# Layer 2's attention masks written over the diagonal blocks alone, with the unmasked block as a product of its own

## The chip, the cores and the metric

The kernel runs on one core of a Trainium2 chip. The metric is the device time of one execution in microseconds (us); the kernel before was timed three times. TensorE (PE in the profile, PEld its weight loads), VectorE (DVE), ScalarE (ACT), GpSimd (POOL) and SyncE (SP, which issues the transfers) run side by side and meet at semaphores.

## The reference

Sixteen images pass through an edge filter, a class token is put in front, and two attention layers and a mixture of experts follow:

```python
edge = abs_edges.sum(axis=1) / 2                        # (16, 256, 256)
h = concatenate([cls_tok, edge], axis=1)                # 257 tokens of width 256
# layer 1: 16 heads of 16, window 128
allowed = (j <= i) & (i - j < WINDOW)
scores = where(allowed, scores, -1e30); attn = softmax(scores); out = attn @ V
# layer 2: rope, 16 query heads, 4 key heads, plain causal mask
scores = where(tril(ones), scores, finfo.min); probs = softmax(scores)
# experts: top 2 of 8, silu(h @ w1.T) * (h @ w3.T) @ w2
```

With 257 tokens an image has the class token and two tiles of 128 tokens. For layer 2 the causal mask over two tiles has three blocks: queries of tile 0 on keys of tile 0 (diagonal), queries of tile 1 on keys of tile 0 (all allowed, so the mask there is zero), queries of tile 1 on keys of tile 1 (diagonal).

## The kernel before, in words

The image phase takes 32 "units" of work, 16 images in each of two layers (`a` is 0 for layer 1 and 1 for layer 2), and each unit has 8 pairs of heads. After it an expert phase (L1216 to L1241) runs over sorted tokens. Each engine goes through the same hand-written order of stages (`run`, L304), in which the stages of several units are mixed. In a run of 8 pairs `now` is the unit whose transposed scores are made, `then` the next unit, and runs of layer 1 and layer 2 alternate. For each pair p the order on TensorE is: a scores stage `s` (of `now` pairs 4 to 7 while p < 4, of `then` pairs 0 to 3 afterwards); at even p the products with the values `pv` and the turned maxima `mt`; a side stage; the transposed scores `st{p}` of `now`; another side stage (projections, transposes, the edge filter).

A scores stage (`scores`, L1033) has a near part and a far part. Near: one mask product over both heads (identity by `mask_s`, 260 columns, L1044), then a product of 130 columns for each head (L1048). Far: for each of two heads a mask product of 258 columns in layer 2 (256 in layer 1, `SKIP`), L1054, and a product of the same width, L1055. VectorE takes maxima from both parts (L1462, L1466).

A transposed stage (`scores_T`, L1097) has for each of two heads a mask product of 384 columns (L1106), a product of 256 columns with the keys of tile 0 as weights (L1107), and one of 128 columns with the keys of tile 1 as weights (L1109). ScalarE takes the exponential of both heads (L832), and both `pv` of that pair and the next `st` wait for it. The masks are bf16; queries and keys are 4-byte.

The bytes that `st` needs from the maxima go from ScalarE by a transfer issued on SP (`qst<-mT`).

Of the kernel before, what the change touches and what calls it, by code (L numbers as in the profile page):

```python
# [7 lines left out]
P = 128  # L8
# [21 lines left out]
QC = P + 2  # L30
SC = QC + 2 * P + 2
KC = 2 * P + 2
TC = 3 * P
# [64 lines left out]
def vit_tower(nc, x, cls_tok, scharr, wqkv1, wout1, ln1, ln2, wqkv2, wo2, gate, w13, w2,  # L98
# [13 lines left out]
    def sem(name):  # L112
        if name not in sems:
            sems[name] = root.enter_context(nc.semaphore(name))
        return sems[name]

    def sb(ctx, name, shape, dt=F32):
        return ctx.enter_context(nc.sbuf_tensor(name, shape, dt))

    with root:  # L120
# [9 lines left out]
        bank = [unit[n // 2][:, n % 2] for n in range(4)]  # L130
# [6 lines left out]
        identb = sb(A, "identb", [P, P], BF16)  # L137
        mask_s = sb(A, "mask_s", [P, 2, SC], BF16)
        mask_t = sb(A, "mask_t", [P, 2, TC], BF16)
# [55 lines left out]
        for s in range(2):  # L195
# [14 lines left out]
            if s == 0:  # L210
                qst = [sb(A, "qst0", [P, NH, 2 * P], F32R)]
                kst = [sb(A, "kst0", [P, NH, KC], F32R)]
# [27 lines left out]
        start = sb(M, "start", [P, NE])  # L240
# [170 lines left out]
        def head_at(n):  # L411

            return n // 2 + n % 2 * PAIRS

        def stack(i, s, a):

            return 0 if (at[0] is last and i * 2 + s == B - 1) else a

        def key_place(n, a):

            return (n, head_at(n) // (NH // NKV))[a]
# [11 lines left out]
        def order_of(i, s, a):  # L433

            if isinstance(i, int):
                n = i * 2 + s
                return min(2 * n + 2, 2 * B - 1) if a else max(2 * n - 1, 0)
            return i * 4 + (2 * s + 2 if a else 2 * s - 1)
# [10 lines left out]
        def wait_met(eng, which, value):  # L449

            if not (isinstance(value, int) and value <= 0):
                eng.wait_ge(which, value)
# [478 lines left out]
        def _(pe):  # L931
# [101 lines left out]
            def scores(i, s, a, p):  # L1033

                units = order_of(i, s, a) * PAIRS
                if (i, s, a, p) == (0, 1, 0, 0):
                    pe.wait_ge(sem("qhead00"), 16 * 5)
                    pe.wait_ge(sem("khead00"), 16 * 4)
                elif p == (PAIRS // 2 if (i, s, a) == (0, 1, 0) else 0):
                    pe.wait_ge(sem(f"qst{a}{s}"), 16 * 5 * (i + 1))  # L1040
                    pe.wait_ge(sem(f"kst{a}{s}"), 16 * 4 * (i + 1))
                near, skip, held = bank[4], SKIP[a], stack(i, s, a)
                wait_met(pe, sem("max"), 2 * (units + p) - 1)
                pe.matmul(near[:, 0:2 * QC].rearrange("p (u c) -> p u c", u=2), identb[:],  # L1044
                          mask_s[:, a, 0:QC].unsqueeze(1).broadcast_to([P, 2, QC]), start=True, stop=False)
                for u in range(2):
                    n = 2 * p + u
                    ins = pe.matmul(near[:, u * QC:(u + 1) * QC], qst[held][:, n, 0:P],  # L1048
                                    kst[held][:, key_place(n, a), 0:QC], start=False, stop=(u == 1))
                ins.then_inc(sem("s"), 1)  # L1050
                wait_met(pe, sem("max"), 2 * (units + p))
                for u in range(2):
                    n = 2 * p + u
                    pe.matmul(bank[u][:, skip:KC], identb[:], mask_s[:, a, QC + skip:SC], start=True, stop=False)  # L1054
                    ins = pe.matmul(bank[u][:, skip:KC], qst[held][:, n, P:2 * P], kst[held][:, key_place(n, a), skip:KC],  # L1055
                                    start=False, stop=True)
                ins.then_inc(sem("s"), 1)

# [38 lines left out]
            def scores_T(i, s, a, p):  # L1097

                units, held = order_of(i, s, a) * PAIRS, stack(i, s, a)
                if p % 2 == 0:  # L1100
                    pe.wait_ge(sem(f"mrow{a}{s}{p // 2 % 2}"), 16 * QUADS * i + 32 * (p // 4 + 1))
                wait_met(pe, sem("exp"), units + p)
                for u in range(2):
                    n = 2 * p + u
                    o = bank[2 + u]
                    pe.matmul(o[:, 0:TC], identb[:], mask_t[:, a], start=True, stop=False)  # L1106
                    pe.matmul(o[:, 0:2 * P], kst[held][:, key_place(n, a), 2:P + 2], qst[held][:, n],  # L1107
                              start=False, stop=False)
                    ins = pe.matmul(o[:, 2 * P:TC], kst[held][:, key_place(n, a), P + 2:KC], qst[held][:, n, P:2 * P],  # L1109
                                    start=False, stop=True)  # L1110
                ins.then_inc(sem("st"), 1)
# [85 lines left out]
            for a in range(2):  # L1197
                share[f"o{a + 1}"] = lambda i, s, a=a: sums_turned(i, s, a)
                for n in range(QUADS):
                    share[f"mt{n}{a}"] = lambda i, s, a=a, n=n: maxima_T(i, s, a, n)  # L1200
                    share[f"pv{n}{a}"] = lambda i, s, a=a, n=n: values(i, s, a, n)
                for n in range(PAIRS):
                    share[f"s{n}{a}"] = lambda i, s, a=a, n=n: scores(i, s, a, n)
                    share[f"st{n}{a}"] = lambda i, s, a=a, n=n: scores_T(i, s, a, n)
# [601 lines left out]
```

## Time and profile before

| what | value |
|---|---|
| runs | 1543.42, 1545.49, 1546.62 us; median 1545.49 |
| the profiled execution | 1546.01 us, its span 1544.1 us |
| TensorE busy, its weight loads | 1323.9 us (86%) x9511, 1067.9 us (69%) x9512 |
| VectorE, ScalarE, GpSimd busy | 882.9, 552.5, 378.3 us |
| image phase, steady part | about 180 to 1017 us of the span |
| expert phase | from about 1140 us |

The profile is of one execution. Busy times count an instruction from its start to its end; TensorE's matmuls overlap each other, so their durations do not add up to elapsed time, and the distance between the starts of two matmuls is the better measure of what one costs.

### The profile page before, as it was taken

The page shows a single profiled execution, that of the slowest core. Times are in us where ns is not written, and L with a number is a line of the kernel's source. Part 1 is how long each engine was busy: PE and PEld are TensorE (multiplying, and loading weights), DVE is VectorE, ACT ScalarE, POOL GpSimd, SP SyncE. Part 2 cuts the span into 40 slices and gives each one's busy share as a digit, 9 for nine tenths or more (in the row PEclk, how much of TensorE's full clock was granted, in tenths as well). Part 3 has the DMA queues.
Part 4 walks back from the last instruction along what each step waited for, and adds up shares of the span by engine and source line. Part 5 has one row for each costly group of instructions (what it writes and reads, how often), then busy time and mean ns, then how long its engine had stood idle before and what let it go on. Part 6 is the DMA issues. An engine that isn't in the chain of part 4 may idle for free.

```text
span 1544.1 us, 28943 instructions
## 1 busy us (share of the span) xinstructions
PE 1323.9 (86%) x9511; PEld 1067.9 (69%) x9512; DVE 882.9 (57%) x3145; ACT 552.5 (36%) x997; POOL 378.3 (24%) x537
## 2 busy tenths in 40 slices
PE   0577799999999999999899999865279999999994
PEld 0465678777777777777777777654158888888883
DVE  4246577777777777777776776734823333333331
ACT  1133244444444444444444444323422222222221
POOL 6001012122122122123122222211213333333332
PEclk9799899999999999999999999967579999999997
DMA  3331524524524524534444433223442222322224
GB/s 124 83 98 50 145 82 117 161 66 131 159 64 128 161 71 121 158 82 120 120 120 120 117 97 104 76 53 113 180 144 48 48 48 49 52 50 48 48 48 130
DMA packets 73863, 151.92 MB, mean 98 GB/s; under 512 B 12299, under 2 KB 51900, under 8 KB 70236
## 3 DMA queue, kind: packets, MB, share of 16 engines
q1 hardware_dynamic: 60078, 131.77, 29.6%
q0 software_dynamic: 13680, 18.77, 7.1%
q8 instruction: 64, 1.05, 0.3%
q14 instruction: 41, 0.34, 0.1%
HBM read 96.99 MB, written 55.33 MB: 99 GB/s over the span
## 4 chain that ended last, share of the span: by engine, by line
PE 63%; DMA 11%; DVE 9%; SPq 5%; ACT 4%; issue 4%; POOL 2%; POOLq 0%; DVEq 0%; ACTq 0%
PE bank L1226 6%; PE unit L1226 6%; PE unit L1106 5%; DMA qst<-mT 4%; PE bank L1082 4%; PE bank L997 4%; PE bank L1029 4%; PE bank L1019 4%; PE unit L1241 3%; PE bank L1241 3%; ACT prob L832 3%; PE unit L1107 3%; DMA qd<-qhl 3%; PE bank L1119 3%; SPq L548 2%
## 5 line engine op out<-in xcount | busy, mean ns | idle before, releaser
L832 ACT ACTIVATE prob<-unit 128x768 f32<-128x768 f32 x256 | 207.8, 812 | 207.4 <-PE unit L1109 201.4
L1107 PE MATMUL unit<-qst,kst 128*128 128x256 f32 x512 | 201.8, 423 | 0.0
L1106 PE MATMUL unit<-mask_t,identb 128*128 128x384 bf16 x512 | 173.2, 338 | 28.4 <-DMA qst<-mT 24.1
L1466 DVE TENSOR_REDUCE mx<-unit 128x2 f32<-128x512 f32 (+1 forms) x256 | 175.4, 685 | 3.4 <-PE unit L1055 2.5
L1055 PE MATMUL unit<-kst,qst 128*128 128x256 f32 (+1 forms) x512 | 159.0, 369 | 0.0
L1054 PE MATMUL unit<-mask_s,identb 128*128 128x256 bf16 (+1 forms) x512 | 138.1, 289 | 4.7 <-DVE mx L1466 4.3
L1461 DVE COPY scls<-bank 128x2 f32<-128x2 f32 x256 | 39.8, 155 | 152.3 <-PE bank L1048 150.3
L443 POOL TENSOR_TENSOR idle<-small 128x1 f32<-128x1 f32 x159 | 30.2, 190 | 388.2 <-DMA acc<-yo,orow 169.6
L1082 PE MATMUL bank<-prob,v 128*17 128x256 f32 (+1 forms) x2048 | 110.6, 334 | 12.9 <-ACT prob L832 6.3
L765 POOL DMA_INDIRECT acc<-yo,orow x72 | 112.7, 1565 | 11.8 <-issue 2.5
L1109 PE MATMUL unit<-qst,kst 128*128 128x128 f32 x512 | 115.1, 225 | 0.0
L1048 PE MATMUL bank<-kst,qst 128*128 128x130 f32 x512 | 109.5, 296 | 0.0
L1107 PEld LDWEIGHTS unit<-qst,kst 128*128 128x128 f32 x512 | 102.8, 201 | 7.1 <-issue 3.4
L1462 DVE TENSOR_REDUCE mx<-bank 128x2 f32<-128x260 f32 x256 | 107.0, 418 | 0.0
L1055 PEld LDWEIGHTS unit<-kst,qst 128*128 128x128 f32 x512 | 105.4, 206 | 0.0
L1226 PE MATMUL unit<-w13h,xT 128*128 x288 | 100.6, 411 | 1.1 <-DVE xT L1718 1.1
L1226 PE MATMUL bank<-w13h,xT 128*128 x288 | 100.4, 410 | 0.2
L1109 PEld LDWEIGHTS unit<-qst,kst 128*128 128x128 f32 x512 | 99.5, 194 | 0.0
L1723 DVE TENSOR_TENSOR sg<-sg,bank 128x512 f32<-128x512 f32 x36 | 24.8, 688 | 124.6 <-ACT sg L910 124.6
L1723 DVE TENSOR_TENSOR sg<-sg,unit 128x512 f32<-128x512 f32 x36 | 24.8, 688 | 120.5 <-ACT sg L910 120.5
L814 ACT ACTIVATE mT<-bank 8x256 f32<-8x256 f32 x128 | 47.0, 367 | 123.7 <-PE bank L1065 123.7
L1082 PEld LDWEIGHTS bank<-prob,v 128*17 128x17 f32 x2048 | 47.5, 97 | 60.7 <-ACT prob L832 25.7
(269 smaller groups left out, 2972.1 us busy)
## 6 DMA issues: line engine op xcount, KB each, us to landing
qst<-qd SPq DMA_DIRECT2D x124, 256.0 KB
qd<-qhl SPq DMA_DIRECT2D x32, 512.0 KB, 2.9
kst<-kd SPq DMA_DIRECT2D x60, 258.0 KB, 5.5
xin<-in_x SPq DMA_DIRECT2D x32, 384.0 KB, 6.7
xt<-hs SPq DMA_DIRECT2D x72, 132.0 KB, 2.1
kd<-khl SPq DMA_DIRECT2D x16, 516.0 KB, 3.9
w13l<-in_w SPq DMA_DIRECT2D x8, 1024.0 KB, 12.9
kst<-kd SPq DMA_DIRECT2D x64, 64.5 KB, 3.0
```

The source lines that it names most:

```text
L765: pool.indirect_dma_start(out=acc, in_=yo[n][:], in_offset=None, compute_op=ALU.add, out_offset=bass.IndirectOffsetOnAxis(ap=orow[n][:, 0: ...
L832: act.activation(prob[p % 4][:], unit[1][:, :, 0:TC], ACT.Exp).then_inc(sem("exp"), 1)
L1048: ins = pe.matmul(near[:, u * QC:(u + 1) * QC], qst[held][:, n, 0:P], kst[held][:, key_place(n, a), 0:QC], start=False, stop=(u == 1))
L1054: pe.matmul(bank[u][:, skip:KC], identb[:], mask_s[:, a, QC + skip:SC], start=True, stop=False)
L1055: ins = pe.matmul(bank[u][:, skip:KC], qst[held][:, n, P:2 * P], kst[held][:, key_place(n, a), skip:KC], start=False, stop=True)
L1082: ins = pe.matmul(bank[5][32 * j:32 * j + HD + 1, c + t * P:c + 2 * P], z.v[a][:, t, h // rep], w[:, t * 2 * P:2 * P + t * P], start=(t == ...
L1106: pe.matmul(o[:, 0:TC], identb[:], mask_t[:, a], start=True, stop=False)
L1107: pe.matmul(o[:, 0:2 * P], kst[held][:, key_place(n, a), 2:P + 2], qst[held][:, n], start=False, stop=False)
L1109: ins = pe.matmul(o[:, 2 * P:TC], kst[held][:, key_place(n, a), P + 2:KC], qst[held][:, n, P:2 * P], start=False, stop=True)
L1226: ins = pe.matmul(bank[2 + 2 * n + half][:], xT[n][:, part, k * P:(k + 1) * P], w[:, bass.ds(e, 1), k, half * FFN:(half + 1) * FFN], start ...
L1462: dve.tensor_reduce(z.mx[:, 0, heads], near, AX.X, ALU.max).then_inc(sem("max"), 1)
L1466: dve.tensor_reduce(z.mx[:, 1, heads], far[:, :, skip:KC], AX.X, ALU.max).then_inc(sem("max"), 1)
```

## The change

In layer 2 the far part masks only the last 128 of its 258 columns; the first 130 (class token and tile 0) get a product of their own, and the last 128 another. The transposed stage masks blocks 0 and 2 of its three blocks of 128 (one product with a strided pattern, 256 columns), and the product of 256 columns becomes two of 128 with the same weights. Layer 1 keeps its shapes.

```diff
-                    pe.matmul(bank[u][:, skip:KC], identb[:], mask_s[:, a, QC + skip:SC], start=True, stop=False)
-                    ins = pe.matmul(bank[u][:, skip:KC], qst[held][:, n, P:2 * P], kst[held][:, key_place(n, a), skip:KC],
+                    masked = (skip, QC)[a]
+                    pe.matmul(bank[u][:, masked:KC], identb[:], mask_s[:, a, QC + masked:SC], start=True, stop=False)
+                    if a == 1:
+                        pe.matmul(bank[u][:, 0:masked], qst[held][:, n, P:2 * P], kst[held][:, key_place(n, a), 0:masked],
+                                  start=False, stop=False)
+                    ins = pe.matmul(bank[u][:, masked:KC], qst[held][:, n, P:2 * P], kst[held][:, key_place(n, a), masked:KC],
                                     start=False, stop=True)
...
-                    pe.matmul(o[:, 0:TC], identb[:], mask_t[:, a], start=True, stop=False)
-                    pe.matmul(o[:, 0:2 * P], kst[held][:, key_place(n, a), 2:P + 2], qst[held][:, n],
-                              start=False, stop=False)
+                    blocks = slice(0, 3, 1 + a)
+                    pe.matmul(o[:, 0:TC].rearrange("p (b c) -> p b c", b=3)[:, blocks], identb[:],
+                              mask_t[:, a].rearrange("p (b c) -> p b c", b=3)[:, blocks], start=True, stop=False)
+                    for b in range(0, 2, 2 - a):
+                        width = (2 * P, P)[a]
+                        pe.matmul(o[:, b * P:b * P + width], kst[held][:, key_place(n, a), 2:P + 2],
+                                  qst[held][:, n, b * P:b * P + width], start=False, stop=False)
```

## Rows read from the trace of the kernel before

**Rows 1.** The profile's page: span, busy time, 40 slices; PEclk is the granted clock.
```profile
span 1544.1 us, 28943 instructions
PE 1323.9 (86%) x9511; PEld 1067.9 (69%) x9512; DVE 882.9 (57%) x3145; ACT 552.5 (36%) x997; POOL 378.3 (24%) x537
PE   0577799999999999999899999865279999999994
DVE  4246577777777777777776776734823333333331
PEclk9799899999999999999999999967579999999997
```

**Rows 2.** Busy time by stretch of the span, us and instruction counts, with granted clock.
```profile
180.00:1017.00 837.00, 782.56 (x6709) 636.14 (x6707) 611.48 (x2218) 371.23 (x661) 181.86 (x256) 1.00 0.40 111
1017.00:1140.00 123.00, 58.56 (x336) 44.74 (x337) 58.53 (x178) 35.62 (x48) 19.31 (x23) 0.60 0.41 147
```

**Rows 3.** The chain that ended last, shares by engine and by line.
```profile
PE 63%; DMA 11%; DVE 9%; SPq 5%; ACT 4%; issue 4%; POOL 2%; POOLq 0%; DVEq 0%; ACTq 0%
```

**Rows 4.** PE's groups by shape, whole span: busy, mean ns, idle before.
```profile
L1107 PE MATMUL unit<-qst,kst 128*128 128x256 f32 x512 | 201.8, 423 | 0.0
L1055 PE MATMUL unit<-kst,qst 128*128 128x258 f32 x256 | 80.0, 371 | 0.0
L1054 PE MATMUL unit<-mask_s,identb 128*128 128x258 bf16 x256 | 69.5, 290 | 2.6 <-DVE mx L1466 2.6
```

**Rows 5.** PE's instructions in order of time: start, us, then what.
```profile
706.54 0.33 PE L1106 MATMUL unit<-mask_t,identb 128*128 128x384 bf16 x1
706.57 0.42 PE L1107 MATMUL unit<-qst,kst 128*128 128x256 f32 x1
706.83 0.22 PE L1109 MATMUL unit<-qst,kst 128*128 128x128 f32 x1
706.89 0.34 PE L1106 MATMUL unit<-mask_t,identb 128*128 128x384 bf16 x1
...
707.24 0.28 PE L1044 MATMUL bank<-mask_s,identb 128*128 128x260 bf16 x1
707.28 0.42 PE L1048 MATMUL bank<-kst,qst 128*128 128x130 f32 x2
707.54 0.28 PE L1054 MATMUL unit<-mask_s,identb 128*128 128x258 bf16 x1
707.58 0.36 PE L1055 MATMUL unit<-kst,qst 128*128 128x258 f32 x1
707.79 0.28 PE L1054 MATMUL unit<-mask_s,identb 128*128 128x258 bf16 x1
```

**Rows 6.** The weight loads beside them.
```profile
707.24 0.31 PEld L1048 LDWEIGHTS bank<-kst,qst 128*128 128x128 f32 x2
707.54 0.20 PEld L1055 LDWEIGHTS unit<-kst,qst 128*128 128x128 f32 x1
```

**Rows 7.** Matmuls and weight loads where neighbours share their weights, in order of time.
```profile
642.37 0.10 PEld L1171 LDWEIGHTS bank<-pick,prefix 128*128 128x128 bf16 x1
642.37 0.18 PE L1171 MATMUL bank<-pick,prefix 128*128 128x8 bf16 x1
642.38 0.10 PEld L1174 LDWEIGHTS bank<-pick,prefix 128*128 128x128 bf16 x1
642.41 0.17 PE L1174 MATMUL bank<-pick,prefix 128*128 128x8 bf16 x1
```

**Rows 8.** Last far product of a layer-2 scores stage and what follows it on PE.
```profile
640.19 0.36 PE L1055 MATMUL unit<-kst,qst 128*128 128x258 f32 x1
640.66 0.41 PE L1082 MATMUL bank<-prob,v 128*17 128x256 f32 x4
...
643.08 0.36 PE L1055 MATMUL unit<-kst,qst 128*128 128x258 f32 x1
643.43 0.34 PE L1106 MATMUL unit<-mask_t,identb 128*128 128x384 bf16 x1
...
646.50 0.36 PE L1055 MATMUL unit<-kst,qst 128*128 128x258 f32 x1
646.79 0.41 PE L1082 MATMUL bank<-prob,v 128*17 128x256 f32 x4
...
656.84 0.36 PE L1055 MATMUL unit<-kst,qst 128*128 128x258 f32 x1
657.04 0.34 PE L1106 MATMUL unit<-mask_t,identb 128*128 128x384 bf16 x1
```

**Rows 9.** Last transposed product of pair 2 in a layer-2 unit, and what follows.
```profile
595.26 0.22 PE L1109 MATMUL unit<-qst,kst 128*128 128x128 f32 x1
595.48 1.99 PE L1029 MATMUL bank<-w_out,yT 128*128 128x256 f32 x8
```

**Rows 10.** PE's waits, whole span: us in total, times, longest.
```profile
PE unit L1106 <- DMA qst<-mT: 24.1, 16, 4.7
PE bank L1065 <- DVE khl L1449: 8.8, 13, 0.7
```

## The prediction, written before the changed kernel was run

> **What bounds the kernel now.** I read the page first. TensorE is busy in nearly every slice of the image phase and VectorE in seven tenths of it [rows 1]; by stretches, the steady image phase of 837 us has 783 us of busy TensorE at the full granted clock, against 611 us of VectorE and 371 us of ScalarE [rows 2]. The chain that ended last runs through TensorE for 63% of the span, with VectorE at 9% and ScalarE at 4% [rows 3]. So extra time in TensorE's stream is mostly paid, except where TensorE then waits for something that the extra work does not delay. The groups by shape say how much the change touches [rows 4]: 256 far halves of layer 2 (L1054 and L1055 at 258 columns), and half of the 512 transposed halves (L1107 counts both layers), 256 again.
>
> **What a matmul costs here.** Durations overlap, so I use starts [rows 5]. A transposed half (one head: 384, 256 and 128 columns) goes from 706.54 to 706.89, 0.35 us for 768 columns. A far half (258 and 258 columns) goes from 707.54 to 707.79, 0.25 us for 516 columns. The difference is 252 columns in 0.10 us, about 2.4 columns per ns, the higher of the two clock levels; what remains is about 0.035 us for three matmuls in one and for two in the other, some 12 ns each (I take 12). 4-byte and bf16 columns stream alike.
>
> The near part in the same rows does not fit this. It has 260, 130 and 130 columns, 520 in all, so 0.217 + 3 x 0.012 = 0.253 us, but takes 0.30 (707.24 to 707.54). The 0.045 us come from a weight load. The two 4-byte loads of L1048 take 0.31 us together, one such load takes 0.20 [rows 6]: the second is 0.11 behind the first. A load overlaps the matmul before it. Behind 260 columns (0.12) it is hidden; behind 130 columns (0.066) it is not, and the step becomes 0.11. So a matmul's step is the larger of columns/2.4 + 12 ns and the load of the next weights, 110 ns where these are 128 columns of 4 bytes and below 66 ns where they are the bf16 identity. Checked: near 120 + 110 + 66 = 296 ns (row: 0.30); far half 120 + 120 = 240 (0.25); transposed half 172 + 119 + 66 = 357 (0.35).
>
> **The change part by part.**
>
> Every new product brings its own load. Where neighbours share their weights today (L1171 and the first L1174 both load the same prefix tile) each matmul still has one [rows 7]. So 512 matmuls and 512 loads are added: one in each of 256 + 256 halves.
>
> Far half after: mask 128 columns, then the load for the 130-column product is no longer hidden: 110; the product of 130 columns before another load: 110; the last of 128 columns before the identity: 66. Sum 286 against 240, +46; against the row's 245 to 250 it is about +40. I take +45 ns. 256 of them are 11.5 us.
>
> Transposed half after: mask 256 columns 119 (this hides one load), two products of 128 columns, each followed by a 4-byte load, 110 + 110, last 66. Sum 405 against 357, +48; the rows' rounding allows up to +54. I take +50 ns. 256 of them are 12.8 us. The masks save 130 x 256 + 128 x 256 columns, 27.5 us at 2.4 columns per ns, and these are in the sums already: the far mask's saving is largely lost because it was what hid a load. The strided pattern of the mask I cost at nothing: the mask product of L1044 writes two heads from a repeated pattern and keeps the step of its columns [rows 5]. VectorE and ScalarE read the same shapes as before.
>
> The Trainium skill has a rule that speaks the other way ("TensorE: Matmul & The Clock Gate", section "Back-to-back issue gap"): a stream of load and matmul pairs at 128 columns runs at about 81 ns per matmul. By it the far half would be 66 + 2 x 81 = 228 ns and the transposed half 347 ns, each 10 to 12 ns less than now; the L1048 rows, at 0.11, disagree.
>
> **What of it is paid.** The transposed stage is followed by ScalarE's exponential, which starts when the stage ends, so a longer stage moves everything behind it. One of a unit's eight (pair 2) is followed by a wait for yT: 0.22 us from L1109 to L1029 [rows 9], where the following step is 0.06 in [rows 5]. Its 0.16 absorbs the stage's 0.10, 16 times: 12.8 - 1.6 = 11.2 us.
>
> The far part lies between a transposed stage and the next use of its exponentials, so a wait for these takes it up. Of the eight scores stages of a layer-2 unit, three wait there: pairs 2 and 6 reach L1082 0.47 us after the last far product (row 640.66) where 0.29 is the step without a wait (646.79), and pair 3 reaches L1106 after 0.35 (643.43) where 0.20 is the step (657.04) [rows 8]. Waits of 0.15 to 0.18 us hold the stage's 0.09 whole. Pair 0 is followed by a wait of TensorE on VectorE (13 times, 8.8 us in total [rows 10]) which goes back to VectorE's maxima; VectorE starts with the near part, unchanged, so I take half as absorbed. That leaves 4.5 of 8: 11.5 x 4.5/8 = 6.5 us. The long waits for the maxima's transfer (24.1 us, 16 times [rows 10]) stand in layer-1 units at pair 2, and between their turned maxima and that wait lies no layer-2 work: they take up nothing.
>
> Sum: 11.2 + 6.5 = +17.7 us. The profiled execution took 1546.01 us around its span of 1544.1, half a us above the median of 1545.49. On the median: 1563.2, I say **1563 us**.
>
> **Bounds.** Above: +54 and +50 ns per half, all paid, 13.8 + 12.8 = 26.6 us, 1572. Below: +48 ns per transposed half, 7/8 paid, and all of the far part absorbed, 10.8 us, 1556. The step of 110 ns is nearest to the L1048 rows, the same kind and size of operands, so I keep to it.
>
> **The rivals.**
>
> Loads fully or mostly overlapped (faster). The near part's 0.11 could come from its two heads sharing one bank or changing weights of a kind that the new products don't. If the step x behind a short product were less, the far half is 66 + 2x and the transposed half 119 + 2x + 66. They break even at x = 87 and 86 ns; only below that does the kernel gain. With loads fully hidden (x = 66) each half saves some 40 ns: 256 x 40 x (7/8 + 4.5/8) = 14.7 us, 1531. Against it: every 4-byte load of 128 columns that has another behind it shows 0.11. Chance 5%. The skill's 81 ns, named above, belongs to this case and would give about 1541.
>
> Same weights, no second load (faster). The new pairs of products share their weights, so one load could serve both. The transposed half would be 119 + 66 + 66 + 66 = 317, the far half 110 + 66 + 66 = 242, so 256 x 40 x 7/8 = 9 us less, 1536.5. [Rows 7] speak against it. 2%. The skill names the principle ("TensorE: Matmul & The Clock Gate", section "Step-by-step: what each phase is for"): weights can be loaded once and used by many matmuls; here it stands with the program, and the trace shows a load per matmul.
>
> Hidden in waits (little slower, or the same). TensorE is free for 54 of 837 us, in stretches; if the transfers and VectorE, not TensorE, set the pace of a unit more often than I found, they take up much of it. Half of 17.7 gives 1554; 7%, of which 2 points within the noise.
>
> All paid and more (slower). The exponentials come later, so VectorE's side stages bunch and TensorE waits anew where it now just makes it: 1573 and above. 5%.
>
> My forecast: 81%.
>
> **How the numbers follow.** Range 1555 to 1572: the two bounds, widened by 1 us below for the spread of 3 us between runs. It holds the forecast's 81% and a part of the "hidden" case. About 0.2% (3 us) is what a measurement can tell from no change. Faster is 5 + 2 = 7%, same 2%, slower 91%.
>
> **What would show it.** Counts of 10023 matmuls and as many loads. In the far part of layer 2, a half of about 0.29 us from mask to mask instead of 0.25; a transposed half of 0.40 instead of 0.35; layer 1's halves unchanged. The wait of L1082 behind pairs 2 and 6 shrinks from 0.18 to 0.09, and the idle time that ACT's exponential ends on TensorE falls. The steady image phase grows by about 16 us, the expert phase by nothing. I am wrong if the halves do not grow (the load is hidden or not issued), or if they do and the span grows by much less (more waits than I counted) or by more than 27 us.

## The result, and the profile after

The changed kernel takes 1565.41 us (median of 4 runs, 1563.38 to 1567.85) against 1544.85 for the kernel before (1543.42 to 1546.62). The ratio is 1.0125, 95% interval 1.0104 to 1.0145, so it is 16 to 22 us slower. The forecast was 1563, range 1555 to 1572. Every median, ratio and span below is of fast runs; one run of the kernel with each mask behind its own product, 2602.97 us, belongs to a slower state and is left out.

The page of the kernel after, to be read beside [rows 1]:

```profile
span 1564.0 us, 29967 instructions
PE 1353.4 (87%) x10023; PEld 1112.1 (71%) x10024; DVE 883.6 (56%) x3145; ACT 552.9 (35%) x997; POOL 378.6 (24%) x537
```

Its chain that ended last, beside [rows 3]:

```profile
PE 68%; DMA 9%; DVE 8%; SPq 4%; issue 4%; ACT 3%; POOL 2%; POOLq 0%; DVEq 0%; ACTq 0%
```

TensorE has 512 more matmuls and 512 more weight loads, and the other engines have the same work. Its share of the chain rises from 63 to 68%, and the shares of transfers, VectorE and ScalarE fall, as they would if TensorE's longer stream ran into some of their waits. The growth lies in the image phase: of the span's last 404 us, the expert phase, TensorE is busy for 381.3 us after and 381.5 before.

TensorE's order of time after, at the place that answers to [rows 5] (start, duration, then what; `x2` counts two instructions in a row):

```profile
720.58 0.28 PE L1111 MATMUL unit<-mask_t,identb 128*128 128x256 bf16 x1
720.62 0.42 PE L1115 MATMUL unit<-qst,kst 128*128 128x128 f32 x2
...
720.99 0.28 PE L1044 MATMUL bank<-mask_s,identb 128*128 128x260 bf16 x1
...
721.29 0.23 PE L1055 MATMUL unit<-mask_s,identb 128*128 128x128 bf16 x1
721.33 0.30 PE L1057 MATMUL unit<-kst,qst 128*128 128x130 f32 x1
721.47 0.27 PE L1059 MATMUL unit<-kst,qst 128*128 128x128 f32 x1
721.59 0.23 PE L1055 MATMUL unit<-mask_s,identb 128*128 128x128 bf16 x1
```

A transposed half goes from 720.58 to 720.99, 0.41 us for 640 columns, where it was 0.35 for 768. A far half goes from 721.29 to 721.59, 0.30 us for 386 columns, where it was 0.25 for 516. Fewer columns, more time. The near part (720.99 to 721.29) is 0.30 as before. Over all stages of layer 2 the medians say the same: from its start to the next instruction a transposed stage of two halves takes 0.81 us instead of 0.70, and a far part 0.69 instead of 0.58.

TensorE's waits after, over the whole span, beside [rows 10]:

```profile
PE unit L1111 <- DMA qst<-mT: 21.0, 15, 4.2
PE bank L1069 <- DVE khl L1457: 8.8, 13, 0.7
```

The wait for the maxima's transfer has fallen from 24.1 to 21.0 us; the other is unchanged. The first figure scatters, however: in the profiles of the other kernels below that are not faster than the one before it lies anywhere from 18.4 to 25.6 us, so the fall alone shows little.

### The profile page after: what moved, and what is told of

Its sections match the earlier page's. It is cut to its first block, busy times and chain, and to the rows that moved or that the text cites. A ratio compares the mean times of both kernels' runs of the same rounds, so it can differ in the third digit from the quotient of the medians.

```text
span 1564.0 us, 29967 instructions
## 1 busy us (share of the span) xinstructions
PE 1353.4 (87%) x10023; PEld 1112.1 (71%) x10024; DVE 883.6 (56%) x3145; ACT 552.9 (35%) x997; POOL 378.6 (24%) x537
## 3 DMA queue, kind: packets, MB, share of 16 engines
q8 instruction: 68, 1.11, 0.3%
## 4 chain that ended last, share of the span: by engine, by line
PE 68%; DMA 9%; DVE 8%; SPq 4%; issue 4%; ACT 3%; POOL 2%; POOLq 0%; DVEq 0%; ACTq 0%
PE bank L1234 6%; PE unit L1234 6%; PE bank L1086 5%; PE unit L1111 4%; PE unit L1115 4%; PE bank L997 4%; PE bank L1029 4%; PE bank L1019 4%; DMA qst<-mT 4%; PE unit L1249 3%; PE bank L1249 3%; PE unit L1059 3%; PE bank L1127 3%; PE unit L1117 2%; PE unit L1055 2%
## 5 line engine op out<-in xcount | busy, mean ns | idle before, releaser
L1115 PE MATMUL unit<-qst,kst 128*128 128x128 f32 (+1 forms) x768 | 211.2, 341 | 0.0
L1111 PE MATMUL unit<-mask_t,identb 128*128 128x384 bf16 (+1 forms) x512 | 160.4, 313 | 25.3 <-DMA qst<-mT 21.0
L1059 PE MATMUL unit<-kst,qst 128*128 128x256 f32 (+1 forms) x512 | 150.8, 324 | 0.0
L1115 PEld LDWEIGHTS unit<-qst,kst 128*128 128x128 f32 x768 | 135.1, 204 | 7.2 <-issue 3.4
L1055 PE MATMUL unit<-mask_s,identb 128*128 128x256 bf16 (+1 forms) x512 | 128.9, 261 | 4.9 <-DVE mx L1474 4.5
L1117 PE MATMUL unit<-qst,kst 128*128 128x128 f32 x512 | 130.7, 255 | 0.0
L1117 PEld LDWEIGHTS unit<-qst,kst 128*128 128x128 f32 x512 | 101.3, 198 | 0.0
L1044 PE MATMUL bank<-mask_s,identb 128*128 128x260 bf16 x256 | 73.7, 288 | 18.0 <-DMA kst<-kd 13.7
## 6 DMA issues: line engine op xcount, KB each, us to landing
w13l<-in_w SPq DMA_DIRECT2D x8, 1024.0 KB, 12.5
```

The costliest lines, as they stand in the source:

```text
L1055: pe.matmul(bank[u][:, masked:KC], identb[:], mask_s[:, a, QC + masked:SC], start=True, stop=False)
L1059: ins = pe.matmul(bank[u][:, masked:KC], qst[held][:, n, P:2 * P], kst[held][:, key_place(n, a), masked:KC], start=False, stop=True)
L1111: pe.matmul(o[:, 0:TC].rearrange("p (b c) -> p b c", b=3)[:, blocks], identb[:], mask_t[:, a].rearrange("p (b c) -> p b c", b=3)[:, blocks ...
L1115: pe.matmul(o[:, b * P:b * P + width], kst[held][:, key_place(n, a), 2:P + 2], qst[held][:, n, b * P:b * P + width], start=False, stop=False)
```

## The experiments

All were timed in five rounds against the kernel before, in groups of four that shared its runs (its medians were 1547.18, 1549.21 and 1546.16 us, with single runs from 1540 to 1556). Only the ratios are compared; microseconds are ratios times that median, unless something else is said.

The spans of the profiles are of one execution each, and one long wait can move them: at the same place in the same image TensorE waited 2.82 us for the maxima's transfer before, 1.79 after and 1.65 with the transposed stage alone changed. So a second measure stands beside the times: the length of one image in TensorE's stream, from the first transposed stage of one layer-1 unit to that of the next layer-1 unit, less the same image's length in the kernel before (58.57 us in the median). The table has the median over the 13 images of the steady part.

| kernel | growth of the median image, us | measured time, us |
|---|---|---|
| whole change, and once more | 1.26, 1.17 | +19.3, +20.4 |
| far part alone | 0.59 | +7.7 |
| transposed stage alone | 0.62 | +6.7 |
| far part split, mask wide | 0.55 | +5.6 |
| cheap load | 0.23 | +1.1 |
| far part, pairs 2, 3, 6 | 0.03 | -1.1 |
| far part, the other five | 0.58 | +9.7 |
| transposed stage, pairs 1, 2 | 0.05 | +4.2 |
| products first, masks last | -0.79 | -11.6 |
| the same, transposed stage alone | -0.66 | -12.1 |
| the same, far part alone | -0.27 | -6.7 |
| products first, each mask behind its own | -0.37 | -4.3 |

Each experiment is told below, most often with the lines that it changes; `...` marks what is left out of a code cut.

**One place at a time.** First the far part alone, the transposed stage as before:

```diff
-                    pe.matmul(bank[u][:, skip:KC], identb[:], mask_s[:, a, QC + skip:SC], start=True, stop=False)
+                    masked = (skip, QC)[a]
+                    pe.matmul(bank[u][:, masked:KC], identb[:], mask_s[:, a, QC + masked:SC], start=True, stop=False)
+                    if a == 1:
+                        pe.matmul(bank[u][:, 0:masked], qst..., kst[..., 0:masked], start=False, stop=False)
...                      (the last product, of columns masked to KC)
```

> Only the far part of the scores is changed (narrow mask, two products); the transposed stage is as before. Theory (a 4-byte weight load that its short neighbour can't hide, and waits for the exponential that take up 3.5 of 8 stages): a layer-2 far half of 0.30 us instead of 0.25, 256 x 0.055 x 4.5/8 = +8 us. Rival (no wait takes anything up): +14 us. Rival (the far part is hidden altogether and the transposed stage carries the whole loss): within 2 us of the kernel before.

Measured: 1.0050 (1.0030 to 1.0070), +7.7 us; the profiled span is 1552.1 against 1544.1. The half is as in the whole change, 0.30 us. The first rival (+14) and the second (nothing) both fall.

Then the transposed stage alone:

```diff
-                    pe.matmul(o[:, 0:TC], identb[:], mask_t[:, a], start=True, stop=False)
-                    pe.matmul(o[:, 0:2 * P], kst[held][:, key_place(n, a), 2:P + 2], qst[held][:, n],
+                    blocks = slice(0, 3, 1 + a)
+                    pe.matmul(o[:, 0:TC]...[:, blocks], identb[:], mask_t[:, a]...[:, blocks], start=True, stop=False)
+                    for b in range(0, 2, 2 - a):
+                        width = (2 * P, P)[a]
+                        pe.matmul(o[:, b * P:b * P + width], ...)
```

> Only the transposed stage is changed; the far part is as before. Theory: a transposed half of 0.41 us instead of 0.355, 256 x 0.056 = 14.3 us, less 1.8 taken up by the wait for yT at pair 2: +12.5 us. The two halves of the change then add up to the whole (+20). Rival (the far part carries it): +6 us or less.

Measured: 1.0043 (1.0023 to 1.0063), +6.7 us; the profiled span is 1554.2, +10.1. Less than expected, and the upper end of the interval, +9.7, is still below 12.5. The rival's "6 us or less" is inside the interval but not shown either: the two places lose about alike. Their sum by ratio, 0.93%, is below the whole's 1.25%, by no more than the three intervals allow; by span it is 18.1 of 19.9 us, and by the median image 1.21 of 1.26, so the places add up. Where the transposed stage is paid is read from the trace in the next section.

**The load or the matmul.** The far part's product is split, but the mask stays wide:

```diff
                     pe.matmul(bank[u][:, skip:KC], identb[:], mask_s[:, a, QC + skip:SC], start=True, stop=False)
+                    masked = (skip, QC)[a]
+                    if a == 1:
+                        pe.matmul(bank[u][:, 0:masked], qst..., kst[..., 0:masked], start=False, stop=False)
...                      (the last product, of columns masked to KC)
```

> The far part's product is split in two, the mask stays 258 columns wide; the transposed stage is as before. Theory of the weight load: the wide mask hides the load that the narrow mask does not, so the far half costs 120 + 110 + 66 = 296 ns, within 15 ns of the narrow-mask form, and the time is that of the far part changed alone, +7 to +9 us. Rival (each matmul has a fixed cost and columns are paid for besides): the narrow mask saves 130 columns = 54 ns per half, so this kernel is 7 to 14 us slower than the far part changed alone.

Measured: 1.0036 (1.0022 to 1.0050), +5.6 us, against +7.7 with the narrow mask: not slower by the rival's 7 to 14, if anything a little faster. So 130 mask columns fewer per half, by estimate 13.9 us of streaming over 256 halves at 2.4 columns per ns, bought nothing. In its trace, TensorE's far half:

```profile
712.76 0.28 PE L1054 MATMUL unit<-mask_s,identb 128*128 128x258 bf16 x1
712.80 0.30 PE L1057 MATMUL unit<-kst,qst 128*128 128x130 f32 x1
...
713.05 0.29 PE L1054 MATMUL unit<-mask_s,identb 128*128 128x258 bf16 x1
```

0.29 us with 516 columns, beside 0.30 with 386.

The sharper test keeps every matmul of the changed kernel, with its columns and place, and makes the added product's load a cheap one. The scores of the unmasked block are left out of the computation.

```diff
-                        pe.matmul(bank[u][:, 0:masked], qst[held][:, n, P:2 * P], kst[...][:, 0:masked], ...)
+                        pe.matmul(bank[u][:, 0:masked], identb[:], mask_s[:, a, QC:QC + masked], ...)
...
-                    for b in range(0, 2, 2 - a):
-                        width = (2 * P, P)[a]
-                        pe.matmul(o[:, b * P:b * P + width], kst..., qst[held][:, n, b * P:b * P + width], ...)
+                    width = (2 * P, P)[a]
+                    pe.matmul(o[:, 0:width], kst..., qst[held][:, n, 0:width], ...)
+                    if a == 1:
+                        pe.matmul(o[:, P:2 * P], identb[:], mask_t[:, a, P:2 * P], start=False, stop=False)
```

> As the changed kernel in number, order, columns and place of the matmuls, but the added product has the bf16 identity as weights and mask columns (zeros) as moving data: the scores of the unmasked block are left out of the maxima and, in the transposed stage, are zero. Only the kind of the weight load differs. Theory of the weight load: far half 66 + 110 + 66 = 242 ns, transposed half 119 + 66 + 110 + 66 = 361 ns, both within 10 ns of the kernel before, so 0 to +4 us. Rival (a fixed cost per added matmul, or the strided mask): +17 to +20 us as the changed kernel.

Measured: 1.0007 (0.9993 to 1.0021), +1.1 us, with the same 10023 matmuls and 10024 loads as the changed kernel. In its trace, TensorE in order of time, with the loads of the far part below:

```profile
708.28 0.27 PE L1111 MATMUL unit<-mask_t,identb 128*128 128x256 bf16 x1
708.64 0.28 PE L1111 MATMUL unit<-mask_t,identb 128*128 128x256 bf16 x1
...
709.31 0.23 PE L1055 MATMUL unit<-mask_s,identb 128*128 128x128 bf16 x1
709.55 0.23 PE L1055 MATMUL unit<-mask_s,identb 128*128 128x128 bf16 x1
```
```profile
709.32 0.10 PEld L1057 LDWEIGHTS unit<-mask_s,identb 128*128 128x128 bf16 x1
709.38 0.19 PEld L1059 LDWEIGHTS unit<-kst,qst 128*128 128x128 f32 x1
```

Transposed half 0.36, far half 0.24, as the load theory has them (361 and 242 ns). A fixed cost per added matmul and a cost of the strided mask are both out as the cause of the loss: it is the 4-byte load behind a short neighbour. Two things are less clean. The added matmul's moving columns became bf16 with its weights; that such columns stream like 4-byte ones is read from [rows 5], not tried here. And the median transposed half is still 0.02 us longer than in the kernel before (0.347 to 0.366), of which the theory has 4 ns; this rest is not explained. The far part's bf16 load takes 0.10 and lets the next one start 0.06 later; a 4-byte load takes 0.19.

**Where it is paid.** The far part is changed for some pairs only: for pairs 2, 3 and 6, whose stage is followed by a wait for an exponential, and in a second kernel for the other five.

```diff
-                    masked = (skip, QC)[a]
-                    if a == 1:
+                    far2 = a == 1 and p in (2, 3, 6)        # second kernel: not in
+                    masked = QC if far2 else skip
+                    if far2:
```

> The change of the far part is made for pairs 2, 3 and 6 of each layer-2 unit alone, the three whose stage is followed by a wait for an exponential; the transposed stage is as before. Theory (the wait takes up the longer stage whole): within 1 us of the kernel before, though TensorE works 128 x 3/8 x 0.11 = 5.3 us more. Rival (the chain needs TensorE's every step): +5 us.

Measured: 0.9993 (0.9976 to 1.0010), -1.1 us. TensorE's rows around pair 2 in that kernel, from the start of the stage to `pv`:

```profile
643.16 0.28 PE L1044 MATMUL bank<-mask_s,identb 128*128 128x260 bf16 x1
...
644.22 0.41 PE L1087 MATMUL bank<-prob,v 128*17 128x256 f32 x4
```

and where the same stage of the kernel before starts (its `pv` is the row at 640.66 in [rows 8]):

```profile
639.61 0.28 PE L1044 MATMUL bank<-mask_s,identb 128*128 128x260 bf16 x1
```

From the stage's start to `pv` it is 1.06 us in the one and 1.05 in the other, although the far part takes 0.1 us more. So the start of `pv` did not move with TensorE's work: it waits for ScalarE's exponential.

> The change of the far part is made for pairs 0, 1, 4, 5 and 7 alone. Theory: all of the loss of the far part, 128 x 5/8 x 0.11 = 8.8 us, up to 1 us more where the next stage's first 4-byte load is exposed as well: +8 to +10 us. Rival: 5/8 of what the far part changed alone cost, +5 us.

Measured: 1.0063 (1.0041 to 1.0085), +9.7 us. Three eighths of the change cost nothing and five eighths cost all of it, as expected, and the median images (0.03 and 0.58 of 0.59) say it more sharply. The rival's +5 is below the interval (its lower end is +6.3).

The same for the transposed stage, pairs 1 and 2 (`d = int(a == 1 and p in (1, 2))` in place of `a` in the changed lines):

> The transposed stage is changed for pairs 1 and 2 of each layer-2 unit alone; the far part is as before. Both are followed by a wait for VectorE's or ScalarE's result ahead of the output projection. Theory (those waits take up 0.11 us each): 0 to +2 us. Rival (a longer transposed stage is always paid, since the exponential starts behind it): 128 x 2/8 x 0.112 = +3.6 us.

Measured: 1.0027 (1.0005 to 1.0049), +0.8 to +7.6 us. This takes in most of the theory's range and the rival's 3.6, so by time it settles nothing. The trace fits neither line of thought. Of the 14 images of the steady part pair 2's stage is taken up by its wait in 13, but pair 1's by a wait in 2 only; the expectation was wrong that pair 1 is followed by a wait in every image. The rows for this stand in the next section.

> The whole change once more, beside the three above on one chip. Theory: +19 to +21 us against the kernel before, 8 to 9 of it from the far part and 10 to 12 from the transposed stage. If it is over 22 the two halves make something together that neither makes alone.

Measured: 1.0132 (1.0102 to 1.0162), +20.4 us. The whole is repeated; nothing shows that the two halves make more together.

**The narrow masks without the split.** If only loads behind short products cost, the masks' saving can be had by leaving the products whole. They come first and open the bank, and the narrow masks are added on top:

```diff
-                    pe.matmul(bank[u][:, skip:KC], identb[:], mask_s[:, a, QC + skip:SC], start=True, stop=False)
+                    masked = (skip, QC)[a]
+                    if a == 0:
+                        pe.matmul(bank[u][:, skip:KC], identb[:], mask_s[:, a, QC + skip:SC], start=True, stop=False)
                     ins = pe.matmul(bank[u][:, skip:KC], qst..., kst...[:, skip:KC], start=(a == 1), stop=(a == 0))
+                if a == 1:
+                    for u in range(2):
+                        ins = pe.matmul(bank[u][:, masked:KC], identb[:], mask_s[:, a, QC + masked:SC], start=False, stop=True)
...
+                    if a == 0:
                         pe.matmul(o[:, 0:TC], identb[:], mask_t[:, a], start=True, stop=False)
                     pe.matmul(o[:, 0:2 * P], kst..., qst[held][:, n], start=(a == 1), stop=False)
                     ins = pe.matmul(o[:, 2 * P:TC], kst..., qst..., start=False, stop=(a == 0))
+                    if a == 1:
+                        ins = pe.matmul(o[:, 0:TC]...[:, 0:3:2], identb[:], mask_t[:, a]...[:, 0:3:2], start=False, stop=True)
```

> The masks of layer 2 are as narrow as in the change, but nothing is split: the whole products come first and open the bank, and the narrow masks are added behind them (both heads' masks last in the far part, each head's mask last in the transposed stage). Theory of the weight load: every 4-byte load now lies behind 256 columns or behind the end of a stage. Transposed half 120 + 66 + 119 = 305 ns instead of 357; far part of both heads 120 + 120 + 66 + 66, less up to two loads now exposed at the stage's edges (44 ns each), so 0.03 to 0.1 us less a stage. With 5 of 8 of each paid: 128 x 5/8 x (0.08 + 0.05) = 10 us, so 7 to 14 us faster than the kernel before. Rival (columns cost nothing, matmuls and their order do): the same count as before, so no change. Rival (a mask into a bank just written by a 4-byte product waits for its end): slower than before.

Measured: 0.9925 (0.9898 to 0.9952), 7 to 16 us faster than the kernel before. TensorE in order of time in this kernel:

```profile
701.97 0.28 PE L1118 MATMUL unit<-mask_t,identb 128*128 128x256 bf16 x1
702.00 0.36 PE L1113 MATMUL unit<-qst,kst 128*128 128x256 f32 x1
702.21 0.22 PE L1115 MATMUL unit<-qst,kst 128*128 128x128 f32 x1
702.27 0.28 PE L1118 MATMUL unit<-mask_t,identb 128*128 128x256 bf16 x1
702.39 0.27 PE L1044 MATMUL bank<-mask_s,identb 128*128 128x260 bf16 x1
...
702.67 0.45 PE L1057 MATMUL unit<-kst,qst 128*128 128x258 f32 x2
702.97 0.29 PE L1061 MATMUL unit<-mask_s,identb 128*128 128x128 bf16 x2
703.09 0.50 PE L1099 MATMUL bank<-ident,stage 128*128 128x128 f32 x3
```

A transposed half is 0.30 us (701.97 to 702.27) where the kernel before has 0.35 and the changed one 0.41. The far part of both heads is 0.42 (702.67 to 703.09). No mask in these rows waits for the product that it is added to.

> Only the transposed stage has product first and the narrow mask last; the far part is as before. Theory: 0.06 to 0.10 us less a stage, 5 of 8 paid: 5 to 8 us faster than the kernel before. Rival: no change.

Measured: 0.9922 (0.9907 to 0.9936), -12.1 us, more than the 5 to 8 expected; the profiled span, 1537.0 against 1544.1, says -7.1.

> Only the far part has the products first and the narrow masks last; the transposed stage is as before. Theory: 0.03 to 0.1 us less a stage, 5 of 8 paid (the rest were waits for the exponential anyway): 2 to 8 us faster than the kernel before. Rival: no change.

Measured: 0.9957 (0.9941 to 0.9974), -6.7 us; the span 1543.0 says -1.1. The two places together (-11.6) are not faster than the transposed stage alone (-12.1), so by time it is not shown what the far part adds to the gain. By the median image it adds little, 0.79 against 0.66 us, and a reason stands in TensorE's waits for the exponential:

```profile
PE bank L1087 <- ACT prob L832: 12.0, 36, 0.9
```

In the kernel before, and with the transposed stage alone turned round, they are 6.3 us in 7 waits: some of what the shorter far part saves is waited away.

> As product first in both places, but in the far part each head's narrow mask follows its own product, so the second head's 4-byte load lies behind 128 mask columns instead of behind the first head's 258. Theory: that step is 110 instead of 66 ns, so the far part takes 0.04 us more a stage than with both masks last, 128 x 5/8 x 0.044 = 3.5 us slower than that kernel, still faster than the kernel before. Rival (loads don't matter): the same time as with both masks last.

Measured: 0.9972 (0.9954 to 0.9991), -4.3 us, so 7.3 us slower by ratio than with both masks last, in the theory's direction and more than its 3.5. The profiled spans, 1537.3 and 1537.6, do not show it; the median image does, longer by 0.42 us, which is 6.7 us over sixteen. Its far part takes 0.49 us in TensorE's rows:

```profile
704.18 0.33 PE L1057 MATMUL unit<-kst,qst 128*128 128x258 f32 x1
704.36 0.23 PE L1060 MATMUL unit<-mask_s,identb 128*128 128x128 bf16 x1
...
704.67 0.50 PE L1098 MATMUL bank<-ident,stage 128*128 128x128 f32 x3
```

So the fastest kernels here are the two with products first and masks last, some 12 us below the kernel before and some 31 below the changed one by ratio (0.9925 against 1.0125); which of the two is faster is open by time, and the median image is 0.13 us shorter with both places.

## Why the prediction was right, and where its steps were off

**What bounds, and that every product brings its load.** Right. TensorE carries 68% of the chain, and the counts are the 10023 and 10024 that follow from a load for each matmul. That the expert phase does not grow was right too.

**The step of a short product.** The mechanism is right: the cheap load takes the loss away, the wide mask does not add to it. The term was sized too small. I took +45 ns for a far half and +50 for a transposed one; the rows give 0.05 (0.25 to 0.30) and 0.06 (0.35 to 0.41), and the medians over all stages 0.11 us for a stage of two halves in both places, where I had 0.09 and 0.10. Had I taken the rows of starts for the far half (0.25 against near's 0.30 with as many columns and one more short product) as they stood, instead of the round 12 ns of overhead, the larger step was there.

**What of the far part is paid.** I took 4.5 of 8. It is 5 of 8, and the two kernels that split the pairs show it (-1.1 and +9.7 us); the trace shows it in the median image, pair by pair: the stages of pairs 0, 1, 4, 5 and 7 grow by 0.11 us, those of 2, 3 and 6, with the wait behind them, by nothing. Pair 0, which I thought half absorbed by the wait on VectorE, is paid in full: that wait is 8.8 us before and after. A small term was missing: where the stage that follows starts with 4-byte loads behind the far part's last 128 columns, that stage grows too. TensorE's rows behind pair 1, in the kernel before and after:

```profile
638.10 0.95 PE L1160 MATMUL bank<-w_gate,yT 128*128 128x8 f32 x8
638.91 0.32 PE L1106 MATMUL unit<-mask_t,identb 128*128 128x384 bf16 x1
```
```profile
650.42 1.01 PE L1168 MATMUL bank<-w_gate,yT 128*128 128x8 f32 x8
651.28 0.32 PE L1111 MATMUL unit<-mask_t,identb 128*128 128x384 bf16 x1
```

0.81 became 0.86 us; behind pair 5 it is 0.03. Five stages and these two make 0.61 us an image, 9.8 us in sixteen, where I had 6.5.

**What of the transposed stage is paid.** Inside the steady part the count was right: seven stages of eight are paid. With this place changed alone, the median stage of pairs 0, 1 and 3 to 7 grows by 0.11 us and nothing between it and the next one shrinks, while pair 2's stage up to `w_out` grows by nothing: the wait for yT behind it [rows 9] takes it up. After, it reads

```profile
666.95 0.27 PE L1117 MATMUL unit<-qst,kst 128*128 128x128 f32 x1
667.11 1.99 PE L1029 MATMUL bank<-w_out,yT 128*128 128x256 f32 x8
```

0.22 became 0.16, of which 0.12 is now the step. A wait that I had not seen stands behind pair 1 in some images: the transposes of `tmp`, ahead of the projection, wait for VectorE. TensorE in one such image, before and after:

```profile
652.71 0.38 PE L1065 MATMUL bank<-ident,nm 128*8 128x128 f32 x2
653.12 0.63 PE L1011 MATMUL bank<-ident,tmp 128*128 128x128 f32 x4
```
```profile
665.52 0.38 PE L1069 MATMUL bank<-ident,nm 128*8 128x128 f32 x2
665.79 0.63 PE L1011 MATMUL bank<-ident,tmp 128*128 128x128 f32 x4
```

0.41 us shrank to 0.27. But only 2 of the 14 images of the steady part have it. In the other twelve the step is 0.22 in both kernels, and pair 1's stage is paid in full:

```profile
593.97 0.38 PE L1065 MATMUL bank<-ident,nm 128*8 128x128 f32 x2
594.19 0.60 PE L1011 MATMUL bank<-ident,tmp 128*128 128x128 f32 x4
```
```profile
605.76 0.38 PE L1069 MATMUL bank<-ident,nm 128*8 128x128 f32 x2
605.98 0.60 PE L1011 MATMUL bank<-ident,tmp 128*128 128x128 f32 x4
```

What I had wrong lies elsewhere, in two waits. One is the layer-1 wait for the maxima's transfer, of which I had said that it takes up nothing. TensorE before and after, with the wait in brackets:

```profile
686.67 0.34 PE L1106 MATMUL unit<-mask_t,identb 128*128 128x384 bf16 x1 [1.17 <-DMA qst<-mT]
```
```profile
699.93 0.34 PE L1111 MATMUL unit<-mask_t,identb 128*128 128x384 bf16 x1 [1.09 <-DMA qst<-mT]
```

It lost 0.08 us here. Single waits of the steady part scatter far more, from 0.87 to 2.82 us before and from 0.56 to 2.24 after; their medians are 1.17 before, 1.04 and 1.06 in the two profiles of the whole change, 1.11 with the transposed stage alone and 1.17 with the far part alone. So it seems to take up about a tenth of a us an image, 1 to 2 us in all; that is a reading of one or two profiles each, and what sets the start of that transfer was not tried.

The other is in the last image, where the granted clock is 0.60 in the mean [rows 2]. There the transposes of `tmp` wait long for VectorE, before, and with the transposed stage alone changed:

```profile
PE bank L1011 <- DVE tmp L1499: 11.8, 4, 9.1
```
```profile
PE bank L1011 <- DVE tmp L1503: 8.5, 4, 6.0
```

The longest of these waits fell from 9.1 to 6.0 us, to 5.8 with the whole change, and from the start of the last layer-2 unit to the end of the span the whole change costs 0.4 us in one profile and 0.9 in the other. This wait scatters as well (11.6 us with the far part alone changed). By this reading fifteen images pay, 7 x 0.11 us each, 11.6 us, less what the transfer's waits take up; the span with this place changed alone was +10.1. The time measured for it, +6.7 us, at most +9.7, is lower than either, and why is open.

**The sum.** I had 11.2 + 6.5 = 17.7 us. The spans of the two places alone give 10.1 + 8.0 and the whole 19.9: the stages were 10 to 20% dearer than I thought, the far part is paid more, and of the transposed stage the last image and perhaps the transfer's waits give something back. The errors partly cancelled, so the forecast lies nearer to the result than its terms to theirs, and that part was luck.

**The rivals.** Loads overlapped: by the Trainium skill's 81 ns per matmul the halves would have shrunk ("TensorE: Matmul & The Clock Gate", section "Back-to-back issue gap"); the new pairs of 128-column products step at 0.11 us and above, as the near part did. Same weights, no second load: out by the counts, and the shared weights did not shorten a step either. Hidden in waits: true for three of eight far stages and one of eight transposed ones, and not enough. All paid and more, 1573 and above: not seen, as these four stages stay hidden.

## What to carry to other kernels

Before narrowing a matmul, look at what weight load it hides: here a 4-byte load of 128 columns sets a step of 0.11 us. By estimate (0.098 us at 2.4 columns per ns, and 12 ns) a product or mask of fewer than about 235 columns ahead of one is then no cheaper for being shorter; the runs have widths of 128, 130 and 256 or more only, so where it turns was not measured. And splitting a product at a block's edge buys a load. To save a mask's columns, keep the product whole, let it open the bank, and add the narrow mask behind it. And of a longer stage look up how much each following wait takes back, in every image and not in one: the image at 653 us shows a wait that twelve others don't have. A difference of two profiled spans can hang on one long wait; a median over the repeats does not.

## What the runs showed of the hardware

A second 4-byte load starts 0.11 to 0.12 us behind the first whether or not its weights are the same (the transposed half loads the same keys twice). The Trainium skill has the rate of a load as columns at 1.2 per ns ("TensorE: Matmul & The Clock Gate", section "LDWEIGHTS (loading the stationary operand)"), by estimate 107 ns for 128; the traces agree for 4-byte weights, with 0.11. Behind the load of the bf16 identity the next load starts 0.06 us later (709.32 to 709.38 in the cheap-load kernel). A strided bf16 mask over two separate blocks steps like a plain one of 256 columns: 0.12 us from 702.27 to 702.39. A mask added to a bank just written by a product starts 0.06 us behind the product of 128 columns (702.21 to 702.27), as soon as a mask for another bank does (706.83 to 706.89 in [rows 5]), so the accumulation itself costs no wait there.
